# A hybrid Mamba-attention-experts block: chunk-end weights taken out of the chunk loop, and the order of sums, gates, block additions, logarithm and activations changed

**Profiler page.** The page is one execution under the profiler, slowest core; times in us unless marked ns, Lnnn a source line. Parts: engine busy times, 40 slices in busy tenths (PEclk is TensorE's granted clock), DMA queues, the critical chain, the costliest instruction groups (busy, mean ns, idle before and its releaser), DMA issues.

```text
span 6774.0 us, 104961 instructions
## 1 busy us (share of the span) xinstructions
PE 5885.6 (87%) x33712; PEld 4055.5 (60%) x33712; DVE 4239.1 (63%) x8201; ACT 3529.3 (52%) x6210; POOL 1581.9 (23%) x1252
## 2 busy tenths in 40 slices
PE   4888989889898988988889898898989989899899
PEld 3556556666566656566665665655656565666656
DVE  6556576665766657676665756657566576665752
ACT  2335555545555555545555455555555555555554
POOL 1013131221312213132231312313122131221314
PEclk9769989999898999989989898998989999899999
DMA  1000000000000000000000000000000000000000
GB/s 55 5 8 8 9 8 3 11 8 9 8 3 11 8 11 6 3 11 8 11 6 11 4 8 11 8 9 8 3 11 8 11 6 3 11 8 11 6 3 8
DMA packets 24078, 61.24 MB, mean 9 GB/s; under 512 B 5074, under 2 KB 5972, under 8 KB 23508
## 3 DMA queue, kind: packets, MB, share of 16 engines
q1 hardware_dynamic: 23508, 54.02, 2.8%
HBM read 41.42 MB, written 12.58 MB: 8 GB/s over the span
## 4 chain that ended last, share of the span: by engine, by line
PE 61%; DVE 18%; issue 9%; ACT 8%; DMA 1%; POOL 1%; ACTq 0%; DVEq 0%; SPq 0%; POOLq 0%
PE h_ps L1188 10%; PE front_ps L1188 8%; PE front_ps L1452 6%; DVE xs L673 6%; PE front_ps L1263 4%; PE front_ps L1436 4%; PE h_ps L1423 3%; PE front_ps L1465 3%; PE front_ps L1341 2%; PE front_ps L1382 2%; PE front_ps L1344 2%; PE y_ps L1221 2%; PE y_ps L1225 2%; PE y_ps L1226 2%; PE y_ps L1222 2%
## 5 line engine op out<-in xcount | busy, mean ns | idle before, releaser
L895 POOL TENSOR_TENSOR h_lo<-h_raw,h_hi 128x512 fp32r<-128x512 f32 x768 | 1086.1, 1419 | 4134.7 <-ACT h_hi L975 4134.5
L1188 PE MATMUL h_ps<-ffn_in,w 128*128 128x512 f32 x3840 | 1077.1, 414 | 87.7 <-ACT h_hi L975 51.2
L974 ACT ACTIVATE h_raw<-h_ps,b 128x512 f32<-128x512 f32 x768 | 528.9, 689 | 934.4 <-PE y_ps L1226 621.1
L1188 PEld LDWEIGHTS h_ps<-ffn_in,w 128*128 128x128 f32 x3840 | 722.1, 197 | 287.5 <-ACT h_hi L975 79.7
L994 ACT ACTIVATE probs<-front_ps 128x512 f32<-128x512 f32 (+3 forms) x1152 | 505.8, 489 | 558.1 <-PE front_ps L1439 371.5
L782 DVE TENSOR_REDUCE mx<-h_ps 128x1 f32<-128x512 f32 (+1 forms) x960 | 493.8, 553 | 410.3 <-PE h_ps L1423 261.5
L673 DVE SCALAR_TENSOR_TENSOR xs<-x_pad,conv_w,xs 128x1024 f32<-128x1024 f32 (+1 forms) x512 | 726.0, 1418 | 18.2
L975 ACT ACTIVATE h_hi<-h_ps,b 128x512 fp32r<-128x512 f32 x768 | 524.6, 683 | 0.0
L1452 PE MATMUL front_ps<-probs,v_tok 128*32 128x512 f32 (+3 forms) x2304 | 503.6, 516 | 0.0
L1452 PE MATMUL front_ps<-probs,ones 128*32 128x512 f32 (+3 forms) x2304 | 503.6, 516 | 0.0
L1436 PEld LDWEIGHTS front_ps<-q_t,k_t 98*128 98x128 f32 x1152 | 217.9, 198 | 414.2 <-ACT probs L994 256.8
(11 more groups left out here) (245 smaller groups left out, 11988.0 us busy)
## 6 DMA issues: line engine op xcount, KB each, us to landing
x_raw<-x_dram SPq DMA_DIRECT2D x16, 512.0 KB, 3.9
x_raw<-x_dram SPq DMA_DIRECT2D x32, 256.0 KB, 5.1
x_res<-x_dram SPq DMA_DIRECT2D x16, 512.0 KB, 4.0
out_dram<-acc SPq DMA_DIRECT2D x32, 256.0 KB, 2.0
group_mean<-group_mean_dram SPq DMA_DIRECT2D x16, 256.0 KB, 5.3
x_res<-x_dram SPq DMA_DIRECT2D x16, 256.0 KB, 4.5
out_dram<-acc SPq DMA_DIRECT2D x32, 128.0 KB, 2.3
w_raw<-w_dram SPq DMA_DIRECT2D x4, 768.0 KB, 4.6
```

Source lines behind the costliest of these rows:

```text
L895: p.tensor_tensor(h_lo[:, u % 2, :], h_raw[:, u % 2, :], h_hi[:, u % 2, :].bitcast(F32), ALU.subtract).then_inc(S["h_lo_ready"], 1)
L974: s.activation(h_raw[:, u % 2, :], up_ps(u), ACT.Gelu, bias=b1[:, col:col + 1])
L1188: last = mm(dst, l, r, start=start and i == 0, stop=stop and i == 4)
```

**Starting point.**

| | before |
|---|---|
| time, median of 3 runs | 6767.56 us |
| the profiled execution's time | 6775.78 us |
| its span | 6774.0 us |
| TensorE matmul, busy | 5885.6 us, 87% |
| VectorE, busy | 4239.1 us, 63% |
| ScalarE, busy | 3529.3 us, 52% |
| GpSimd, busy | 1581.9 us, 23% |
| chain that ended last | PE 61%, DVE 18%, issue 9%, ACT 8% |

**Reference program.**

```python
# x: (16, 192, 32, 32) float32; per image 1024 tokens of 192 channels
x = x + mamba_like(group_norm(x))        # stage A
t = tokens(x)
t = t + causal_attention(layer_norm(t))  # 6 heads of 32
t = t + experts(layer_norm(t))           # 4 experts, hidden size 768, the best 2 of 4 gates per token

# stage A, the part that the change touches
zxbcdt = u @ in_proj_w.T                 # z 384, x 384, B 32, C 32, dt 12
dt  = softplus(dt + dt_bias)             # 12 heads
xBC = silu(conv3x3_depthwise(xBC) + conv_b)
dA = dt * A;  dA_cs = cumsum(dA) in each chunk of 128 tokens
att = (C @ B^T) * exp(dA_cs_i - dA_cs_j) * dt_j, causal
states = sum_j B_j * exp(dA_cs_end - dA_cs_j) * dt_j * x_j    # the chunk-end weights
new = carry * exp(dA_cs_end) + states
y = att @ x + C * exp(dA_cs) @ carry + D * x

# experts: out = sum_e gate_e * (gelu(x @ w1[e] + b1[e]) @ w2[e] + b2[e])
```

**Change tried.** The product that gives the chunk-end weights' exponents is made once for all 8 chunks, ahead of the loop, in a bank of its own (`ends`), with one exponential and one multiplication by dt; the loop's per-chunk product, its 12 more columns in `decays` and its multiplication go. In the tail, block 7's addition goes behind the first gate instructions, and the exponential of the gates behind the first half's residual sum. The gates' transpose goes behind units 0 to 2 into another bank, and its spread over `gates_t` from ahead of the convolution to behind tap 5 of tile 0. Blocks 0 and 1 are added within tiles 1 and 3 instead of behind them. On ScalarE the logarithm goes ahead of all SiLUs, and the SiLUs and z copies are interleaved. In a chunk, the four copies into `state_bd` go from behind the first of three exponentials to behind the third.

```diff
@@ psum_plan
+    add(("ends",), 2, "act")
@@ VectorE, convolution
-                if experts:
-                    spread_gates(it)
                 for m in range(CONV_TILES):
                     ...
+                        if experts and (m, t) == (0, 5):
+                            spread_gates(it)
+                        if experts and (m, t) == (1, 5):
+                            add_outputs(it, 0)
+                        if experts and (m, t) == (3, 3):
+                            add_outputs(it, 1)
                     last.then_inc(S["conv_done"], 1)
                     if m > 0:
                         time_steps(m)
-                    if experts and m == 1:
-                        add_outputs(it, 0)
-
-                if experts:
-                    add_outputs(it, 1)
@@ VectorE, ahead of the chunk loop, and in it
+                dve.wait_ge(reader(("ends",)), read(it, ("ends",)))
+                link(v.tensor_tensor(w_dt, w_dt, dt_t[:], ALU.mult))
...
+                    v.tensor_tensor(x_w[:, c % 2], x_tok, w_dt[:, c, :].unsqueeze(2).to_broadcast([P, NH, HEADDIM]),
+                                    ALU.mult).then_inc(S["drained_dve"], 1)
                     dve.wait_ge(reader(("decay", c)), read(it, ("decay", c)))
-                    link(v.tensor_tensor(w_dt, decays[:, c % 2, D_INNER:D_INNER + NH], dt_t[:, c, :], ALU.mult))
-                    v.tensor_tensor(x_w[:, c % 2], x_tok, w_dt.unsqueeze(2).to_broadcast([P, NH, HEADDIM]),
-                                    ALU.mult).then_inc(S["drained_dve"], 1)
@@ VectorE, tail
-                if experts:
-                    add_outputs(it, 7)
...
                 v.tensor_tensor(lgt, lgt, col.unsqueeze(2).to_broadcast([P, CH, EXPERTS]), ALU.subtract).then_inc(S["gate_in"], 1)
+                if experts:
+                    add_outputs(it, 7)
@@ ScalarE, convolution
+                act.wait_ge(S["dt_one"], at(it, "dt_one", 1))
+                s.activation(dt_tmp[:, 3], dt_tmp[:, 2], ACT.Ln).then_inc(S["dt_log"], 1)
                 silu(0)
                 silu(1)
-                for m in range(4, CONV_TILES + G):
-                    projected(m)
-                act.wait_ge(S["dt_one"], at(it, "dt_one", 1))
-                s.activation(dt_tmp[:, 3], dt_tmp[:, 2], ACT.Ln).then_inc(S["dt_log"], 1)
                 silu(2)
+                projected(4)
+                projected(5)
                 silu(3)
+                projected(6)
+                out_of(("ends",), w_dt, bank(("ends",))[:, 0:CH * NH].rearrange("p (c h) -> p c h", c=CH), ACT.Exp)
@@ ScalarE, chunk loop
                     for g in range(G):
                         out_of(("d", c, g), att[:, g * HPG:(g + 1) * HPG, :],
                                bank(("d", c, g)).rearrange("p (h i) -> p h i", h=HPG), ACT.Exp)
-                        if g == 0 and c > 0:
+                    if c > 0:
...
                                 last = s.activation(state_bd[rows, :, r * HEADDIM:(r + 1) * HEADDIM], state[rows, :, :], ACT.Copy)
@@ ScalarE, tail
+                start_sum(0)
                 act.wait_ge(S["gate_in"], at(it, "gate_in", 1))
                 s.activation(gt[:, 1], gt[:, 0], ACT.Exp).then_inc(S["gate_exp"], 1)
-                start_sum(0)
                 start_sum(1)
@@ TensorE
-                pe.wait_ge(S["drained_act"], prev(nx, "drained_act", RANK[("t2t", HALVES - 1, 1)] + 1))
+                pe.wait_ge(S["drained_act"], prev(nx, "drained_act", RANK[("t2t", 0, 0)] + 1))
...
-                        if m == 0:
-                            gates_across(it)
                         if m == 2:
                             finish(it, 0)
                         if m == 4:
                             finish(it, 1)
                         for u in range(3 * m, 3 * m + 3 if m < 4 else 0):
                             unit(it, u)
+                        if m == 0:
+                            gates_across(it)
...
+                pe.wait_ge(S["da_ready"], at(it, "da_ready", 1))
+                pe.wait_ge(reader(before(("ends",))), freed(it, ("ends",)))
+                mm(bank(("ends",))[:, 0:CH * NH], strict[:], da_t[:].rearrange("p c h -> p (c h)"), start=True, stop=True).then_inc(S["filled"], 1)
...
-                        mm(ps[:, D_INNER:D_INNER + NH], strict[:], da_t[:, c, :], start=True, stop=True).then_inc(S["filled"], 1)
+                        last.then_inc(S["filled"], 1)
```

More of the change, by code:

```diff
@@ L138 @@
 RANK = {n: i for who in ORDER for i, n in enumerate(ORDER[who])}
-DVE_STEPS = 113
+DVE_STEPS = 106
 GN_STEPS = 4
@@ L215, in hybrid_block @@
         c_b = [x1[:, 7, 0:P + D_STATE], x1[:, 4, 0:P + D_STATE]]
-        w_dt = x1[:, 7, P + D_STATE:P + D_STATE + NH]
+        w_dt = x1[:, 2, 0:CH * NH].rearrange("p (c h) -> p c h", c=CH)
         dt_tmp = x1[:, 0:2, :].rearrange("p a (b h) -> p (a b) h", h=NH).rearrange("p (k c) h -> p k c h", c=CH)
@@ L237, in hybrid_block @@
         c_dec = sb("c_dec", [P, 2, G, P], F32, part)
-        decays = sb("decays", [P, 2, D_INNER + NH], F32, part)
+        decays = sb("decays", [P, 2, D_INNER], F32, part)
         state = sb("state", [P, G, HEADDIM], F32, part)
@@ L281, in hybrid_block @@
         y_ps = ctx.enter_context(nc.psum_tensor("y_ps", [P, 2, 512], F32))
+        gates_ps = front_ps[0:32, 3, 256:256 + P]
         gn_ps = {"mean": front_ps[:, 3, 256:258], "var": front_ps[:, 3, 260:262]}
@@ L511, in spread_gates @@
             def spread_gates(nx):
-                rows = front_ps[0:32, 2, 0:P]
+                rows = gates_ps
                 dve.wait_ge(S["gt_filled"], prev(nx, "gt_filled", 1))
@@ L692, in chunk_operands @@
                     v.tensor_tensor(x_dt[:, c % 2], x_tok, dt_t[:, c, :].unsqueeze(2).to_broadcast([P, NH, HEADDIM]), ALU.mult)
+                    v.tensor_tensor(x_w[:, c % 2], x_tok, w_dt[:, c, :].unsqueeze(2).to_broadcast([P, NH, HEADDIM]),
+                                    ALU.mult).then_inc(S["drained_dve"], 1)
                     dve.wait_ge(reader(("decay", c)), read(it, ("decay", c)))
-                    link(v.tensor_tensor(w_dt, decays[:, c % 2, D_INNER:D_INNER + NH], dt_t[:, c, :], ALU.mult))
-                    v.tensor_tensor(x_w[:, c % 2], x_tok, w_dt.unsqueeze(2).to_broadcast([P, NH, HEADDIM]),
-                                    ALU.mult).then_inc(S["drained_dve"], 1)
                     dve.wait_ge(reader(("c4", c)), read(it, ("c4", c)))
-                    v.tensor_tensor(c_dec[:, c % 2], decays[:, c % 2, 0:D_INNER].rearrange("p (g t) -> p g t", g=G),
+                    v.tensor_tensor(c_dec[:, c % 2], decays[:, c % 2, :].rearrange("p (g t) -> p g t", g=G),
                                     bank(("c4", c))[:, 0:P].unsqueeze(1).to_broadcast([P, G, P]),
@@ L1052, in front @@
                     gate_row(it, 1)
+                act.wait_ge(S["dt_one"], at(it, "dt_one", 1))
+                s.activation(dt_tmp[:, 3], dt_tmp[:, 2], ACT.Ln).then_inc(S["dt_log"], 1)
                 silu(0)
                 silu(1)
-                for m in range(4, CONV_TILES + G):
-                    projected(m)
-                act.wait_ge(S["dt_one"], at(it, "dt_one", 1))
-                s.activation(dt_tmp[:, 3], dt_tmp[:, 2], ACT.Ln).then_inc(S["dt_log"], 1)
                 silu(2)
+                projected(4)
+                projected(5)
                 silu(3)
+                projected(6)
+                out_of(("ends",), w_dt, bank(("ends",))[:, 0:CH * NH].rearrange("p (c h) -> p c h", c=CH), ACT.Exp)
                 for c in range(CH):
-                    out_of(("decay", c), decays[:, c % 2], bank(("decay", c))[:, 0:D_INNER + NH], ACT.Exp)
+                    out_of(("decay", c), decays[:, c % 2], bank(("decay", c))[:, 0:D_INNER], ACT.Exp)
                     out_of(("c4", c), c_b[c % 2], bank(("c4", c))[:, 0:P + D_STATE])
@@ L1069, in front @@
                                bank(("d", c, g)).rearrange("p (h i) -> p h i", h=HPG), ACT.Exp)
-                        if g == 0 and c > 0:
[L1071 to L1076, removed]
+                    if c > 0:
+                        act.wait_ge(S["state_ready"], at(it, "state_ready", c))
+                        act.wait_ge(S["sbd_ready"], at(it, "sbd_ready", c))
+                        for r in range(HPG):
+                            rows = slice(r * D_STATE, (r + 1) * D_STATE)
+                            last = s.activation(state_bd[rows, :, r * HEADDIM:(r + 1) * HEADDIM], state[rows, :, :], ACT.Copy)
+                        last.then_inc(S["sbd_ready"], 1)
                 def gelus(*units):
@@ L1244, in gates_across @@
                 pe.wait_ge(S["gates_ready"], prev(nx, "gates_ready", 1))
-                pe.wait_ge(S["drained_act"], prev(nx, "drained_act", RANK[("t2t", HALVES - 1, 1)] + 1))
-                nc.tensor.transpose(front_ps[0:32, 2, 0:P], gates[:].rearrange("p c e -> p (c e)"), ident[:]).then_inc(S["gt_filled"], 1)
```

(14 more changed lines are left out.)

**Outcome.** The kernel now needs 0.9% more time.

The kernel became slower: 6829.25 us (median of 4 runs, 6825.66 to 6844.70) against 6769.89 us (the kernel before, also 4 runs), a ratio of 1.009 with a 95% interval of 1.0077 to 1.0103. Forecast were 6727 us and a range up to 6762 us.

The account below looks back on a forecast made before the run. The prediction took VectorE to bound the conv stage, and TensorE's wait for VectorE's decay products the chunk loop: 6767.6 us less 21 (conv stage) and 20 (chunks) gives about 6727 us, range 6690 to 6762 us.

Parts of the forecast that it names:

- That spread (L515 and three more) now lies between the taps: Conv stage: the gates' spread, 1.47 us, no longer precedes the first tap but runs on VectorE between taps.
- Block 0's addition comes about 4.5 us earlier: Conv stage: moved into tile 1, block 0's addition was to start about 4.5 us earlier, shortening TensorE's wait of 7.06 us.
- TensorE's wait of 7 us: Conv stage: TensorE's wait of 7.06 us was to shorten because block 0's addition comes about 4.5 us earlier.
- the forecast added 4.1 us to 56.1: Conv stage: spread (1.4 us) and block 1's addition (2.7 us) move tile 3's last tap from 3000.9 to 3005.0 us.
- the first tap was to come 10.7 us after the store's issue: Tail to conv stage: first tap waits for the projection's copy, not the spread, at about 2944.75 instead of 2944.79 us.
- the store comes 0.9 us later: Tail: block 7's addition goes behind four gate instructions, 0.19 us each plus latency, so the store follows 0.9 us later.
- the two SiLUs, the logarithm and the table loads: End of conv stage: this ScalarE work no longer delays TensorE's transposes, which waited 5.43 us; they start at 3006.4 us.
- the sign forecast for the rest: Conv stage overall: a gain, with transposes starting 1.4 us sooner in 15 images, 21 us.
- the chunk: Chunk loop: TensorE's next product waits only for ScalarE's copy of c4; 0.2 us a chunk, about 20 us in all.
- VectorE had slack for the 12-column product: Chunk loop: the 12-column product leaves VectorE's queue, but VectorE has slack there.
- The named way to a slower kernel: Conv stage: GpSimd's subtractions meet more taps, tile 3 slips 4 us more, loop gains nothing: about 6807 us; slower 0.10.

**Why the prediction was wrong.**

It forecast 6727 us, 0.6% faster; the kernel took 6829 us, 0.9% slower. The main cause of the measured outcome: the gates' spread moved behind tap 5 of tile 0, and TensorE's product for dt, which shares PSUM bank 3 with the transposed gates, waits for it. In the image followed TensorE stood 4.5 us (75 us in all 15) and then took 5.1 us instead of 2.6 for that product, at half clock; block 0's experts ended later, and VectorE, whose addition for block 0 had moved ahead of three taps, stood 7.9 us (109 us more than before in the whole run). With the spread at tap 2 and nothing else changed the kernel took 6740 us, 89 us less, and those 109 us were gone.

- Failed: "That spread (L515 and three more) now lies between the taps. Block 0's addition comes about 4.5 us earlier". The spread was priced as 1.47 us of VectorE's time, with nothing on who waits for it. The addition was taken to find its data ready. In the kernel before it would have, since block 0's units ended at 2967 us there, ahead of the place that the addition moved to; but the same diff delays those units. Counted from the first tap the addition started at 30.6 us, no earlier than before (30.7 us), and TensorE's wait of 7 us, which was to become shorter, became a wait of VectorE, which bounds the stage. From the first tap to the end of the last one the forecast added 4.1 us to 56.1; 8.8 us were measured in the mean, and 2.2 us with the spread at tap 2, where the addition did start 5.1 us earlier.
- Failed, by 1.6 us an image: the first tap was to come 10.7 us after the store's issue and came after 12.3 us. The tail was followed through the store and the projection, but not through the exponential, which now comes behind the first sum, and so behind the store, and a table load of 1.28 us. VectorE's last gate instruction ends at 2961.33 us, and 2.9 us pass from there to the first tap, 13 times in 14 passes of the loop. With the exponential alone put back the first tap came 9.7 us after the store and the kernel took 6783 us, 46 us less; with the spread at tap 2 as well, 6720 us, only 20 us less than with the spread alone, because VectorE then waited for the gates' transpose (39.7 us in all, 5.2 without the exponential's move) and 1.3 us an image were lost at the start of the chunk loop.
- Right: the store comes 0.9 us later, by four gate instructions. The tail took 42.4 us instead of 41.5.
- Right in kind: the two SiLUs, the logarithm and the table loads no longer stand ahead of the transposes, whose wait of 5.43 us is gone, and the transposes start 1.3 us after the last tap's end, as forecast, where it was 6.9 us. TensorE's idle time did not go with it: it now stands 5.2 us ahead of its last projection products, for ScalarE's copies of z. With the spread at tap 2 the stretch from the store to the load of `x_res` is 137.1 us against 140.4, which is the sign forecast for the rest.
- Right, its size too small: the chunk. Forecast were 0.2 us, measured 0.32 (6.96 to 6.64 us), and it hangs on the order of the copies into state_bd: with them put back the period was 6.96 us and the span 34 us longer. The estimate took only the 0.24 us between the end of VectorE's products and the end of ScalarE's copy of c4. The rest is the step to TensorE's product: before the change it started 0.13 us behind VectorE's end (3041.66 to 3041.79 us), after it 0.05 us behind the copy's end (3056.22 to 3056.27 us). That VectorE had slack for the 12-column product was right as well.
- The named way to a slower kernel, GpSimd meeting more taps, was not it: the taps (L673) took 717.1 us instead of 726.0. But it is real. With block 0's addition put back behind tile 1 the wait of 109 us went and the taps took 36 us more, and the kernel took 6787 us, 42 us less than the changed one.

The Trainium skill, SBUF — State Buffer, in "Who interferes with whom", says that a VectorE instruction with two SBUF inputs contends with a GpSimd instruction that reads SBUF. The trace agrees. In the changed kernel five taps take 6.57 us, 1.3 us each, while GpSimd does nothing, and three take 6.85 us, 2.2 to 2.4 us each, while it subtracts (VectorE's line, then GpSimd's):

```profile
2997.36 6.85 DVE L673 SCALAR_TENSOR_TENSOR xs<-x_pad,conv_w,xs 128x1024 f32<-128x1024 f32 x3
```

```profile
2997.36 3.53 POOL L896 TENSOR_TENSOR h_lo<-h_raw,h_hi 128x512 fp32r<-128x512 f32 x2 [5.14 <-ACT h_hi L976]
```

Where the subtraction falls on an idle VectorE it lengthens no tap, and so removing a wait of VectorE brings some of these collisions back.

**What to carry to other kernels.**

When an instruction moves, look up every engine that waits for its semaphore before you price its own length: here 1.5 us of moved work kept TensorE waiting for 4.5 us, with half its clock behind that, and in the end stopped VectorE itself for 7.9 us. Put a join with another engine inside a run of independent work only if the other side is ready there in the changed program, not in the old one; behind the run the same delay of TensorE stopped VectorE no more, and the kernel took 42 us less. And a wait that hides a fixed cost, such as a loop's jump, is worth keeping where it is until the cost has another place to hide.

**What the runs showed of the hardware.**

- Between 2.9 and 3.1 us pass on VectorE from the last instruction of the loop's body to the first of the next pass, with no semaphore to wait for: 38.4 us in 13 waits for 14 passes. In the kernel before, and with the gates' exponential put back, no such line appears: there VectorE waits 5.99 us for the transposed gates, or 6.70 us for the projection's copy, and these waits are long enough to hide it. The Trainium skill, Runtime: NRT & Kernel Launch, "Instruction fetch mechanics", says that a taken branch to a target outside the two pages held makes the engine fetch it first. That would fit the count of 13; no run here shows the fetch itself.
- TensorE's granted clock was still 0.94 on average in the 4.4 us in which it did nothing, and 0.50 in the 5.2 us of small products behind them, then 0.52 in the next 4.7 us: the price of the pause, 2.5 us on a product of 2.6 us and 2 us on the unit behind, was paid after it. With a pause of 1.48 us the same products ran at 1.00, and only the 3.4 us behind them at 0.51. Where TensorE did not pause there at all (both moves put back), the clock stayed at 1.00 throughout.
